# Experts stage: resident weights, a software-pipelined feed-forward and the threshold search interleaved with it

**Trace summary.** How to read it: one execution, slowest core, us unless ns; L and a number is a source line. 1 busy time by engine, 2 the same in 40 slices (tenths; PEclk the granted TensorE clock), 3 DMA queues, 4 the chain that set the end, 5 groups by cost and what they waited for, 6 DMA issues and landing times. The chain is left out here.

```text
span 5872.2 us, 149075 instructions
## 1 busy us (share of the span) xinstructions
PE 4768.2 (81%) x55030; PEld 3126.4 (53%) x55030; DVE 4184.1 (71%) x5662; ACT 2929.4 (50%) x4796; POOL 2687.4 (46%) x1428
## 2 busy tenths in 40 slices
PE   3754777654888857999999899998999899999995
PEld 2533444431334425666666666666666666666664
DVE  4354111143665658999999889898998898999995
ACT  0001222212554435666666666666666666666663
POOL 0000000011000017777777677776767677777772
PEclk8665889876999978999999999999999999999997
DMA  0000000103111011111211121112111121111111
GB/s 21 0 9 0 28 29 24 32 20 62 22 27 27 12 43 47 36 36 36 62 36 36 36 58 36 35 36 49 49 36 33 41 56 33 34 40 40 37 37 48
DMA packets 154626, 202.75 MB, mean 35 GB/s; under 512 B 42073, under 2 KB 80867, under 8 KB 152815
## 3 DMA queue, kind: packets, MB, share of 16 engines
q1 hardware_dynamic: 154512, 201.17, 14.6%
HBM read 63.67 MB, written 11.53 MB: 13 GB/s over the span
## 5 line engine op out<-in xcount | busy, mean ns | idle before, releaser
L1818 POOL TENSOR_TENSOR d_rnorm<-d_sq_clip,neg_half 128x32 f32<-128x32 f32 x192 | 1048.7, 5462 | 70.9 <-DVE d_sq_clip L1650 70.4
L1808 POOL TENSOR_TENSOR d_qk_swap<-d_qk_raw,d_rot 128x512 f32<-128x512 f32 x768 | 960.7, 1284 | 15.2 <-ACT d_qk_raw L1493 14.1
L1267 PE MATMUL d_pair<-d_wqkv,d_xin 128*128 (+1 forms) x1536 | 756.0, 616 | 91.9 <-DVE d_probs L1671 39.3
L99 POOL TENSOR_TENSOR ln_post_rstd<-ln_post_var,neg_half 128x8 f32<-128x8 f32 x16 | 26.6, 1661 | 1586.4 <-DVE ln_post_var L80 1586.4
L961 DVE TENSOR_REDUCE c_mx<-c_ps 128x1 f32<-128x512 f32 (+3 forms) x768 | 396.9, 554 | 266.7 <-PE c_ps L812 260.5
L1795 POOL TENSOR_TENSOR d_probs<-d_probs,d_prec 128x1024 f32<-128x1024 f32 x192 | 368.9, 1921 | 466.6 <-DVE d_prec L1682 466.6
L1279 PE MATMUL d_pair<-ident,d_qk_part 128*128 128x128 f32 x3072 | 430.4, 279 | 140.7 <-DVE d_qk_part L1661 137.7
L1279 PEld LDWEIGHTS d_pair<-ident,d_qk_part 128*128 128x128 f32 x3072 | 358.4, 143 | 322.2 <-issue 242.8
L1632 DVE TENSOR_TENSOR d_qk_part<-d_qk_raw,d_rot 128x1024 f32<-128x1024 f32 x384 | 471.8, 1229 | 47.2 <-issue 34.3
L939 ACT ACTIVATE c_pt<-c_ps 128x512 f32<-128x512 f32 (+1 forms) x640 | 330.5, 557 | 290.7 <-PE c_ps L827 286.6
L1493 ACT ACTIVATE d_qk_raw<-d_pair 128x512 f32<-128x512 f32 x768 | 424.7, 592 | 96.8 <-PE d_pair L1267 96.5
(11 more groups left out here) (248 smaller groups left out, 9509.0 us busy)
## 6 DMA issues: line engine op xcount, KB each, us to landing
d_band<-d_own_t SPq DMA_DIRECT2D x768, 64.0 KB, 2.0
d_band<-d_prev_t SPq DMA_DIRECT2D x576, 64.0 KB, 2.0
d_v_prev<-d_v SPq DMA_DIRECT2D x192, 128.0 KB, 2.3
b_w<-in_L_ffn_w SPq DMA_DIRECT2D x64, 256.0 KB, 3.4
d_band_prev<-d_prev_t SPq DMA_DIRECT2D x192, 64.0 KB, 2.0
d_wqkv<-in_L_ffn_Wqkv SPq DMA_DIRECT2D x6, 1536.0 KB, 8.9
c_qp<-c_q_scratch SPq DMA_DIRECT2D x96, 64.0 KB
c_kp<-c_k_scratch SPq DMA_DIRECT2D x96, 64.0 KB
```

The source lines that it names most:

```text
L1267: eng.matmul(bank(QK_AT[u][c]), xin[p][:, :], wqkv[:, bass.ds(par, 1), c * 512:(c + 1) * 512].rearrange("p l n -> p (l n)"), start=True, s ...
L1808: mm = eng.tensor_tensor(qk_swap[:, which, :, out:out + hd], qk_raw[:, which, :, src:src + hd], rot[:, bass.ds(par, 1), which, 1, bass.ds( ...
L1818: eng.tensor_tensor(rnorm[:, :], sq_clip[:, :], neg_half[:, 0:2 * HEADS], ALU.pow).then_inc(rn_ready, 1)
```

**Starting point.**

| | before |
|---|---|
| time, median of 3 runs (lowest to highest) | 5879.48 us (5873.65 to 5885.23) |
| time of the profiled execution | 5873.94 us |
| span of the profiled execution, mean granted TensorE clock | 5872.2 us, 0.922 |
| TensorE matmul / weight load busy | 81% / 53% |
| VectorE / ScalarE / GpSimd busy | 71% / 50% / 46% |
| experts stage in the trace | about 431 to 1256 us |

**Computes.**

```python
def _L0_ffn_ref(x, router_w, w1, b1, w2, b2):      # E = 8 experts, 128 -> 512 -> 128
    capacity = max(1, int(Sz * CAP_FACTOR / E) + 1)              # 1024 * 2 / 8 + 1 = 257
    scores = jax.nn.softmax(jnp.einsum('bsd,ed->bse', x, router_w), axis=-1)
    scores_t = jnp.swapaxes(scores, 1, 2)
    gate_vals, sel_idx = jax.lax.top_k(scores_t, capacity)
    tokens = x[b_idx, sel_idx]
    h = jnp.einsum('becd,edh->bech', tokens, w1) + b1[None, :, None, :]
    h = jax.nn.gelu(h, approximate=False)
    y = jnp.einsum('bech,ehd->becd', h, w2) + b2[None, :, None, :]
    gated = y * gate_vals[..., None]
    return jnp.zeros_like(x).at[b_idx, sel_idx].add(gated)
```

**Modification.** All weights of the eight experts are loaded into SBUF once, at the start of the stage, with twelve DMAs, and every engine waits for all of them before the feed-forward. The transposes read `y_all` directly, four to a PSUM bank, and are copied out 512 columns at a time by ScalarE and VectorE in turn. On TensorE the first layer of the next half is issued before the second layer of this one. ScalarE runs the Gelus of the next half, then copies the second layer's result from PSUM into one of 16 ring slots in SBUF; VectorE works on the ring slot. The 31 counting matmuls of the search are placed among the feed-forward matmuls of the first eleven halves, three to a half, and VectorE begins to drain the ring when the search is over. `y_all` is cleared by GpSimd in place of VectorE. The first 16 halves are unrolled, the 32 in the middle are a loop of two turns of 16, the last 16 are unrolled again.

```diff
+    HALVES = 2 * E
+    N = BATCH * HALVES
+    RING = 16
+    GROUPS = NT // 4
+    W_DMAS = 3 + E
...
-        w1 = [sb(f"w1_{k}", [P, HID]) for k in range(2)]
-        w2 = [sb(f"w2_{k}", [P, HC, D]) for k in range(2)]
-        b1 = [sb(f"b1_{k}", [P, HC]) for k in range(2)]
-        b2 = [sb(f"b2_{k}", [P, D]) for k in range(2)]
+        w1 = sb("w1", [P, E, HID])
+        w2 = sb("w2", [P, E, HC, D])
+        b1 = sb("b1", [P, E, HC])
+        b2 = sb("b2", [P, E, D])
         ht = [sb(f"ht{k}", [P, HC, 512]) for k in range(2)]
-        part = sb("part", [P, TB, D])
+        ring = sb("ring", [P, RING, 4, D])
...
+        def halves(step):
+
+            for i in range(HALVES):
+                step(0, i, i)
+
+        def later_halves(eng, step):
+
+            with eng.Fori(1, BATCH - 1) as b:
+                for i in range(HALVES):
+                    step(b, i, b * HALVES + i)
+            for i in range(HALVES):
+                step(BATCH - 1, i, (BATCH - 1) * HALVES + i)
...
-                    eng.wait_ge(expert_used, n * 2)
-                    one = bass.ds(e, 1)
-                    eng.dma_start(w1[u][:, :], dram["L0_ffn_w1"][one].rearrange("e d h -> (e d) h")).then_inc(w_in[u], 16)
-                    eng.dma_start(w2[u][:, :, :], dram["L0_ffn_w2"][one].rearrange("e (c p) d -> p (e c) d", p=P)).then_inc(w_in[u], 16)
-                    eng.dma_start(b1[u][:, :], dram["b_b1"][one].rearrange("e p c -> (e p) c")).then_inc(w_in[u], 16)
-                    eng.dma_start(b2[u][:, :], dram["L0_ffn_b2"][one].broadcast_to((P, D))).then_inc(w_in[u], 16)
-
-                pairs(eng, step)
-            W_DMAS = 4
+                eng.dma_start(w1[:, :, :], dram["L0_ffn_w1"].rearrange("e d h -> d e h")).then_inc(w_in, 16)
+                eng.dma_start(b1[:, :, :], dram["b_b1"].rearrange("e p c -> p e c")).then_inc(w_in, 16)
+                for e in range(E):
+                    eng.dma_start(w2[:, e, :, :], dram["L0_ffn_w2"][e].rearrange("(c p) d -> p c d", p=P)).then_inc(w_in, 16)
+                eng.dma_start(b2[:].rearrange("p e d -> p (e d)"), dram["L0_ffn_b2"].rearrange("e d -> (e d)").partition_broadcast(P)).then_inc(w_in, 16)
+                eng.wait_ge(w_in, 16 * W_DMAS)
...
+                eng.wait_ge(turned, GROUPS)
+                eng.memset(y_all[:], 0.0)
+                eng.drain().then_inc(zeroed, 1)
...
-                with eng.Fori(0, NT // 2) as pair:
-                    for u in range(2):
-                        n = pair * 2 + u
-                        eng.wait_ge(xin_ready, n + 1)
-                        eng.wait_ge(xt_ready, pair * 2)
-                        eng.transpose(pm[u][:, 0:P], xin[u][:, :], ident[:, :]).then_inc(turned, 1)
-
-                eng.wait_ge(xt_ready, NT)
+                for g in range(GROUPS):
+                    if g >= 4:
+                        eng.wait_ge((xt_act, xt_dve)[g % 2], g // 2 - 1)
+                    for t in range(4):
+                        mm = eng.transpose(ph[g % 4][:, t * P:(t + 1) * P], y_all[:, 4 * g + t, :], ident[:, :])
+                    mm.then_inc(turned, 1)
+
                 for n in range(NT):
-                    mm = eng.matmul(ph[0][:, n * E:(n + 1) * E], xt[:, n * P:(n + 1) * P], router[:, :], start=True, stop=True,
+                    if n % 4 == 0:
+                        eng.wait_ge((xt_act, xt_dve)[(n // 4) % 2], n // 8 + 1)
+                    mm = eng.matmul(pm[1][:, n * E:(n + 1) * E], xt[:, n * P:(n + 1) * P], router[:, :], start=True, stop=True,
                                     skip_group_check=True)
                 mm.then_inc(routed, 1)
 
                 eng.wait_ge(ones_ready, 1)
-                with eng.Fori(0, 30) as k:
+                eng.wait_ge(w_in, 16 * W_DMAS)
+
+                def counted(k):
                     eng.wait_ge(count_ready, k + 1)
                     eng.matmul(pm[0][:, 0:BATCH * E], ones[:, :], count[:, :], start=True, stop=True).then_inc(total_ready, 1)
-                eng.wait_ge(count_ready, 31)
-                eng.matmul(pm[0][:, 0:BATCH * E], ones[:, :], count[:, :], start=True, stop=True).then_inc(total_ready, 1)
-                eng.wait_ge(eq_ready, 1)
-                flat = equal[:].rearrange("p a t -> p (a t)")
-                eng.matmul(ph[1][:, 0:NT * E], before[:, :], flat, start=True, stop=True)
-                eng.matmul(ph[2][:, 0:NT * E], ones[:, :], flat, start=True, stop=True).then_inc(rank_ready, 1)
-                eng.wait_ge(ranks_read, 1)
-
-                def step(b, e, m, u, n):
-                    eng.wait_ge(w_in[u], (n + 1) * (16 * W_DMAS))
-                    for half in range(2):
+
+                def ranked():
+                    eng.wait_ge(eq_ready, 1)
+                    flat = equal[:].rearrange("p a t -> p (a t)")
+                    eng.matmul(pm[1][:, 0:NT * E], before[:, :], flat, start=True, stop=True, skip_group_check=True)
+                    eng.matmul(pm[1][:, NT * E:2 * NT * E], ones[:, :], flat, start=True, stop=True, skip_group_check=True).then_inc(rank_ready, 1)
+
+                def widened(b, i, n, c):
+                    half, e = i % 2, i // 2
+                    if not (isinstance(n, int) and n == 0):
+                        eng.wait_ge(gelu_done, 4 * n + c - 3)
+                    at = b * SEQ + half * 512
+                    cols = xt[:, at:at + 512] if isinstance(b, int) else xt[:, bass.ds(at, 512)]
+                    eng.matmul(ph[c][:, :], w1[:, e, c * P:(c + 1) * P], cols, start=True, stop=True).then_inc(h_done, 1)
+
+                def narrowed(i, n, lo, hi):
+                    e = i // 2
+                    if lo == 0:
+                        eng.wait_ge(gelu_done, 4 * n + 4)
+                        if not (isinstance(n, int) and n < 2):
+                            eng.wait_ge(copied, n - 1)
+                    for t in range(lo, hi):
                         for c in range(HC):
-                            if half:
-                                eng.wait_ge(gelu_done, m * 8 + c + 1)
-                            eng.matmul(ph[c][:, :], w1[u][:, c * P:(c + 1) * P], xt[:, bass.ds(b * SEQ + half * 512, 512)],
-                                       start=True, stop=True).then_inc(h_done, 1)
-                        eng.wait_ge(gelu_done, m * 8 + half * 4 + 4)
-                        eng.wait_ge(part_done, m * 2 + half)
-                        for t in range(4):
-                            for c in range(HC):
-                                mm = eng.matmul(py[half][:, t, :], ht[half][:, c, t * P:(t + 1) * P], w2[u][:, c, :],
-                                                start=(t == 0 and c == 0), stop=(c == HC - 1), skip_group_check=True)
+                            mm = eng.matmul(py[i % 2][:, t, :], ht[i % 2][:, c, t * P:(t + 1) * P], w2[:, e, c, :],
+                                            start=(t == 0 and c == 0), stop=(c == HC - 1), skip_group_check=True)
+                    if hi == 4:
                         mm.then_inc(y_done, 1)
 
-                pairs(eng, step)
+                def step(b, i, n):
+                    routing = isinstance(n, int) and n < HALVES
+                    last = isinstance(n, int) and n == N - 1
+                    after = (b, i + 1, n + 1) if i + 1 < HALVES else (b + 1, 0, n + 1)
+                    if not last:
+                        for c in range(HC - 1):
+                            widened(*after, c)
+                    if routing and 3 * n < 31:
+                        counted(3 * n)
+                    if not last:
+                        widened(*after, HC - 1)
+                    narrowed(i, n, 0, 2)
+                    if routing and 3 * n + 1 < 31:
+                        counted(3 * n + 1)
+                    narrowed(i, n, 2, 4)
+                    if routing and 3 * n + 2 < 31:
+                        counted(3 * n + 2)
+                    if routing and n == 31 // 3 + 1:
+                        ranked()
+
+                for c in range(HC):
+                    widened(0, 0, 0, c)
+                halves(step)
+                later_halves(eng, step)
 
             @block.scalar
             def _(eng):
-                with eng.Fori(0, NT // 2) as pair:
-                    for u in range(2):
-                        n = pair * 2 + u
-                        eng.wait_ge(turned, n + 1)
-                        eng.activation(xt[:, bass.ds(n * P, P)], pm[u][:, 0:P], ACT.Copy).then_inc(xt_ready, 1)
+                for g in range(0, GROUPS, 2):
+                    eng.wait_ge(turned, g + 1)
+                    eng.activation(xt[:, g * 512:(g + 1) * 512], ph[g % 4][:, :], ACT.Copy).then_inc(xt_act, 1)
                 eng.wait_ge(routed, 1)
-                eng.activation(score[:].rearrange("p b e t -> p b t e"), ph[0][:, 0:NT * E].rearrange("p (b t e) -> p b t e", b=BATCH, t=TB),
```

(96 more changed lines are left out.)

**Outcome.** The edit saved 5.6% of the run time.

| | before | after |
|---|---|---|
| time, median of 4 runs (lowest to highest) | 5881.4 us (5873.65 to 5885.23) | 5550.23 us (5546.55 to 5558.31) |
| ratio, 95% interval | | 0.9439 (0.9426 to 0.9452) |
| span of the profiled execution, granted clock | 5872.2 us, 0.922 | 5544.4 us, 0.942 |

A forecast was written before the change was run, and what follows sets the result against it. TensorE was taken to set the end of the experts stage: 25 + 7 + 461 + 12 + 7 + 10 = 522 us in place of 825, saving about 303 us, giving 5576 us, range 5552 to 5620.

The forecast's parts named there:

- the wait for the Gelu: Feed-forward: TensorE idles 0.86 us in each of 64 halves for the last Gelu; issuing the next first layer earlier hides it.
- the search alone on TensorE: Ahead of the feed-forward: some 90 us of threshold search, in which TensorE waits 73.6 us for VectorE.
- the time for the head: Start of the experts stage: shrinks from 34 us to about 25; loading all weights, mostly beside it, costs perhaps 7.
- the time of a half: Feed-forward: TensorE's own 3.60 + 3.67 us less overlap, about 7.2 us, so 64 halves take 461 us.
- three smaller terms: Experts stage: 12 us for the search's products, 7 us for its stalls, 10 us for slow-clock start and VectorE tail.
- Resident weights remove 126 us of waits and the slow passes behind each gap.: Feed-forward: removes 126 us of waiting for the next expert pair's weights, and slow first-layer passes, 3 us in most of 16 pairs.
- The search adds 12 us of products and 7 of stalls.: First eleven halves: 31 small products at about 0.4 us add 12 us; stalls on VectorE's 2.4 us share add 7.
- A slow start and VectorE's tail add 10 us.: Experts stage: a start at slow clock and VectorE's work at the end together add 10 us.
- Every later stage is unchanged.: Stages after the experts: the change acts only on the experts stage, so all later ones stay as they were.
- The strongest way to end slower, half the clock under dense work.: Experts stage: at half clock every half takes about 14 us, stage some 930 us, kernel about 5985; slower given 0.01.

**Why the prediction was wrong, and where it was right.**

The prediction was 5576 us, with a range of 5552 to 5620; the kernel took 5550.23 us, 1.8 us below the range. The direction was right, and so were the named causes: waits for weights, slow passes behind them, the wait for the Gelu, the search alone on TensorE. What failed were sizes: the time for the head (forecast 32 us with the weights, measured 17.6) and the time of a half (forecast 7.2 us, measured 7.01) were too large, and three smaller terms were too.

**The main cause of the measured outcome is that TensorE, whose work sets the end of the experts stage, hardly stands idle any more and hardly runs at half its clock there.** The stage, with the norms behind it, fell from 876.1 to 537.7 us. Half of that is the weights: with nothing but resident weights added to the kernel before, the stage fell by 168.6 us. The search put ahead of the feed-forward again costs 82.2 us, the first layer put back behind the Gelu wait 67.1 us, and the new head alone gains 25.4 us.

Point by point, for the stretch from the first transpose to the last addition, which had been 825 us and now takes 486.4 (the prediction said 522):

- *Resident weights remove 126 us of waits and the slow passes behind each gap.* Right. What is left is one wait of 2.9 us at the start, and the first layer's busy time fell by 36 us. The Trainium skill's page "TensorE: Matmul & The Clock Gate", section "HAM oscillation — how this bites in real kernels", describes this pattern: a wait for operands that recurs in a loop puts the array back to the slow clock each time, and the price is paid at every turn. The trace agrees: eight passes took 6.60 us behind a gap and 3.60 us otherwise, and with the weights resident and the order of work as before, the feed-forward's granted clock went from 0.89 to 1.00.
- *A half takes about 7.2 us, 64 take 461.* This step was mis-sized: it is 7.01 us and 449 us. The sum was 3.60 + 3.67 us, less 0.07 for overlap. The 3.60 is a duration, and holds 0.16 us by which the last pass is shown beyond the start of the next: from start to start the first layer takes 3.44 us. The 3.67 is the second layer from start to start in the kernel before, and holds 0.10 us that it pays only when it starts behind a wait (its train is 3.83 us long there and 3.73 in the changed kernel): it takes 3.57. For the same two reasons the Gelu wait, named at 0.86 us a half, costs 1.11 (8.12 us a half before, 7.01 after). With that order put back into the changed kernel the wait was named at 0.78 us and cost 1.04, a half taking 8.05 us. This term is 12 us of the miss.
- *The head shrinks from 34 us to about 25, and the weights cost perhaps 7 more.* This step was mis-sized the most: 17.6 us in place of 32. The forecast gives no working for its 25 us; it is close to what TensorE was busy in the head before (24.8 us in 34), at half the clock throughout, and if it comes from there it carries that clock over to matmuls that now run without gaps. The mean granted clock of the head became 0.69, and the new head put alone into the kernel before took 14.3 us from first transpose to scores, in place of 33.5. The 4.8 MB of weights came at 230 GB/s, most of it during the transposes and the router, and cost 2.9 us in place of 7. Together 14 us of the miss.
- *The search adds 12 us of products and 7 of stalls.* In all 4 us too large: it and the ranking add 15.2 us, the stalls being 4.9. The 0.4 us taken for one product was the mean of one of its two passes at half the clock (a product took 0.64 us); at full clock a product adds 0.31 us, 9.5 in all, and the ranking 0.9. The reading that one of the three pieces of matmul work is shorter than VectorE's share of a round was right: the only stall, 0.49 us, is there, ten times. In the Trainium skill, "Perfetto Trace Analysis", section "Optimization Strategy", says that a kernel whose busiest engine changes over time can gain by interleaving those regimes. The trace agrees: about 92 us of search and ranking, in which TensorE mostly waited, became 15, and with the search put ahead of the feed-forward again the stage took 82.2 us more.
- *A slow start and VectorE's tail add 10 us.* It was 5: 2 us of half-clock passes at the start, and 3 us from the last matmul to the last addition.
- *Every later stage is unchanged.* Right for the code, but not a number to count on: the transformer stage of the after trace took 15.3 us more than that of before, and the stages ahead of the experts 3.8 us less. Unchanged code moved the total by more than the distance to the edge of the range, and towards it: that the total came so close to the range is luck.
- *The strongest way to end slower, half the clock under dense work.* It did not happen; the granted clock was 1.00 in every stretch of the feed-forward from 452 us on.

So the miss is two terms, head and half, worth 14 and 12 of the 36 us by which the stage came out shorter than forecast; the smaller terms gave 9 more, and the other stages took 11 us back in the profiled execution.

**What to carry to other kernels.**

Take the period of a pipelined TensorE loop from start to start of the same instruction, never from a sum of durations, and price a wait by the difference of two such periods: a wait named at 0.78 us cost 1.04, and one named at 0.86 cost 1.11. A gap in front of TensorE costs the gap and the slow passes behind it (here 126 and 36 to 39 us), and rows taken at half the clock must be rescaled when the change closes the gaps around them. When a latency-bound search and a throughput-bound matmul stream stand one behind the other on the same engine, placing the search's steps among the matmuls makes most of it disappear (82 us here). A piece of matmul work between two steps that is shorter than the other engine's turn costs only the difference: 0.49 us in each of ten halves here, on one piece of three.

**What the runs showed of the hardware that was not expected.**

- Identical code of the local transformer took between 3675.0 and 3706.3 us in six profiled executions, 0.85%, at a granted clock of 0.98 in all six: for a change of some tens of us in a long program the stage's own length is the better witness.
- The moment at which the clock rises in a dense stretch varies: the same head took 14.3 us (mean granted clock 0.69 in its window) in one kernel and 17.5 us (0.59) in another.
- The four parts were additive to 1.5% (343.3 against 338.4 us), though three of them (weights, head, search) change the granted clock.
